# A graph network of eight layers on one core: moved seams, one-scan edge ordering with 14 early pair blocks, and 1 MB basis transfers

## The chip, the cores and the metric

One Trainium2 chip, one core of it. The metric is the device time of one execution in microseconds (us), from the profiled runs and the timed runs alike. The median of three runs of the kernel before is 1639.6 us (1638.82 to 1644.99).

## The reference, cut to what matters

1250 nodes with 512 features each, 20000 edges with a source, a destination, a type and a weight; the edges come sorted by destination. Eight layers in four blocks, each block with a residual addition and a normalization ahead of it:

```python
h = relu(layernorm(x)); x = x + RGCN(h)      # 2 layers: w[r] = sum_b att[r,b]*basis[b] (30 bases of 512x512, 2 relations)
                                             # msg = (sigmoid(h@gate[r]) * h) @ w[r], summed per destination, + h@root + bias
h = relu(layernorm(x)); x = x + CONV(h)      # 2 layers: relu(node_scale * (h@W0) + A_weight @ (h@W1) + b), then (h+x)*0.5
h = relu(layernorm(x)); x = x + SAGE(h)      # 3 layers: h@Ws_self + (A_count @ h / degree) @ Ws_neigh + b
h = relu(layernorm(x)); x = x + GAT(h)       # attention with 4 heads of 128
```

A sum over the edges of a destination is computed as a product with a dense 1250x1250 matrix, so the kernel first builds those matrices (counts by relation, weights) from the edge list.

## The kernel before, in words

**The work.** Nodes are cut into 10 tiles of 125. The edges are ordered into 100 buckets (destination tile by source tile) of 256 slots. Two buckets make a *pair*; there are 50 pairs, five for each of ten tables. For each pair DVE builds one-hot blocks ("heat", L1410 to L1413), PE multiplies them into PSUM ("pair", L729 to L735) and ScalarE empties them into the counts and weights ("empty_pair", L1070 to L1073), which are also stored to DRAM.

**Ordering (DVE, L1273 to L1321).** The edges lie as 80 rows of 250. The tile number of each node is found by nine compares (L1276 to L1278). The rank of an edge in its bucket comes from a scan over 10 x 250 elements of float32 (L1291); the last column of each row is carried to the next row by a small product on PE (L705), and the scan is run a second time with the carried starts (L1306), masked and reduced (L1308, L1309). PE turns the places to node layout (L717) and DVE copies them to `slot` (L1349).

**Scatter (POOL, L633).** 160 indirect transfers write the edge records into a table in DRAM, 20 for the first tenth, then 16 for each. POOL also loads each finished tenth back ("load_table", L625), in its own order between the scatters, two places. DVE takes a loaded table apart ("split_edges", L1380 to L1387).

**The first basis (SP, PE).** SP fetches `basis1` in 60 transfers of 512 KB into a ring of four places (L452); PE multiplies each with a small diagonal that ScalarE makes (L1094) and so sums the 30 bases for both relations (L751). Written into PE's order in this loop are the small products of the ordering and, from transfer 42 on, every fourth step a pair: five pairs in all. x is loaded by ScalarE's queue at the start (L1036).

**The second basis.** DVE sums it in 60 steps (L1345) from halves of 512 KB that SP fetches (L443): 8 early, three in each tile of the first products, 22 in the first aggregation. The first 23 steps have four places, the others two.

**The first products (RGCN0).** For each of ten tiles PE does: transposes of the next tile (L774), gate, two relation products and the self product (L780), with five pairs of the next table between them. DVE's order for a tile holds the low parts (L1421), three sums, five heats, one split and the self term (L1436).

**From there.** PE waits until all pairs are emptied, reads a flag that says whether a slower general path is needed, and waits for the next layer's weights, which POOL loads when the last self product is done (L588 to L592). Then it aggregates ten tiles (L844), while DVE does each tile's epilogue (L1559 to L1563) and after it two or three sums of the second basis. When all sums are done (`w2_ready`), PE makes the products of RGCN1, tile by tile with the transposes between. Each later layer is the same: transpose tile 0 and 1, wait for ScalarE's copy of them (L1107), products, then ten aggregations (L837 for CONV, L850 for SAGE) and an epilogue on DVE.

SP's and POOL's orders are written out by hand: an instruction that waits holds back all that stands behind it on that queue.

Of the kernel before, what the change touches and what calls it, by code (L numbers as in the profile page):

```python
# [7 lines left out]
F32 = mybir.dt.float32  # L8
# [95 lines left out]
PAIR_AT = 42  # L104


def build(nc, a, out):
    ctx = ExitStack()
    with ctx:
# [58 lines left out]
        tile_hot = arena[0:RP, 4250:4250 + NT * RC].rearrange("p (k c) -> p k c", k=NT)  # L168
        same_dst = arena[0:RP, 6750:6750 + NT * RC].rearrange("p (k c) -> p k c", k=NT)
        running = arena[0:RP, 9250:9250 + NT * RC].rearrange("p (k c) -> p k c", k=NT)  # L170
# [4 lines left out]
        starts = arena[0:RP, 12000:12000 + NT]  # L175
# [124 lines left out]
        basis_in = [sem(f"basis_in{n}") for n in range(4)]  # L300
# [127 lines left out]
        def _(sp):  # L428
# [16 lines left out]

            for n in range(NBAS):
# [5 lines left out]
                sp.dma_start(basis_ring[:, n % 4],  # L452
                             a["L0_gnn_basis1"].rearrange("(j b) i f -> j (b i f)", b=2)[j].rearrange("(p x) -> p x", p=128)[:, x0:x0 + 1024]
                             ).then_inc(basis_in[n % 4], 16)
# [99 lines left out]
        def _(pool):  # L554
# [65 lines left out]
            def load_table(t):  # L620

                pool.wait_ge(scattered[t], 16 * (columns_before(t + 1) - columns_before(t)))
                if t >= 2:
                    pool.wait_ge(table_used, t - 1)
                pool.dma_start(table[:, t % 2], table_d.rearrange("(p j) f -> p j f", p=128)[:, TILE_CHUNKS * t:TILE_CHUNKS * (t + 1), :]).then_inc(table_in[t % 2], 16)  # L625

# [59 lines left out]
        def _(pe):  # L686
# [51 lines left out]

            for n in range(NBAS):
# [7 lines left out]
                pe.wait_ge(basis_in[n % 4], 16 * (n // 4 + 1))  # L747
# [1020 lines left out]
```

## Time and profile before

| what | value |
|---|---|
| median of the runs | 1639.6 us |
| the profiled execution: its own time | 1640.54 us |
| its span | 1638.7 us |
| PE busy | 1482.7 us (90%) |
| DVE busy | 782.7 us (48%) |
| ScalarE busy | 382.3 us (23%) |
| POOL busy | 312.7 us (19%) |
| mean granted TensorE clock | 0.968 |
| moved by DMA | 136.73 MB |

A share of busy time is an average over stages with different limits; each stage has to be read for itself. PE counts matmuls, PEld their weight loads, which overlap them. The granted clock is a share of 2.4 GHz. In a timeline the number in brackets is the idle time ahead of a group and what ended it; "x16" counts the instructions of a merged group. A float32 matmul is recorded twice, so four records of L751 are the two products of one 512 KB half.

### The profile page before, as it was taken

Reading aid. Unit: us, or ns where it says so; the run is one execution under the profiler, and the core shown is the slowest. Engines: PE = TensorE matmul, PEld = TensorE weight load, DVE = VectorE, ACT = ScalarE, POOL = GpSimd, SP = SyncE. Lnnn points to the kernel's source line nnn. Section 1 sums busy time; section 2 is a strip of 40 time slices with the busy share of each in tenths; the row PEclk is TensorE's granted clock in tenths of the full one; section 3 lists DMA queues with packets and bytes.
Section 4 is the critical chain, followed back from the end, with each engine's and each line's share of the span. In section 5 each row is a group of like instructions: output and inputs, shape, how many; then the busy total and the mean of one; then the engine's idle time right before and its main releaser. Section 6 shows DMA issues by size and latency. Waiting matters only on the chain.

```text
span 1638.7 us, 14347 instructions
## 1 busy us (share of the span) xinstructions
PE 1482.7 (90%) x5653; PEld 872.5 (53%) x5653; DVE 782.7 (48%) x1102; ACT 382.3 (23%) x609; POOL 312.7 (19%) x308
## 2 busy tenths in 40 slices
PE   4888999876997999999999999999999999997676
PEld 1334555443884456864444444446646646644676
DVE  6564899684673112333211334312212213588997
ACT  1122333222212112211000100110010111326786
POOL 2578888830000001110100011000000001100000
PEclk9999999888998999999999999999999999989999
DMA  9898443333330003245300042621001002210011
GB/s 229 264 319 252 109 112 91 95 93 121 103 120 34 0 0 109 76 108 108 97 0 0 0 120 82 141 56 59 0 0 59 1 1 80 73 63 32 32 50 46
DMA packets 57114, 136.73 MB, mean 83 GB/s; under 512 B 17886, under 2 KB 29488, under 8 KB 56403
## 3 DMA queue, kind: packets, MB, share of 16 engines
q1 hardware_dynamic: 23964, 75.92, 15.3%
q0 software_dynamic: 18800, 47.76, 11.3%
q10 hardware_dynamic: 14270, 11.94, 2.8%
q8 instruction: 55, 0.90, 0.2%
q14 instruction: 25, 0.20, 0.0%
HBM read 109.33 MB, written 22.93 MB: 81 GB/s over the span
## 4 chain that ended last, share of the span: by engine, by line
PE 66%; POOL 14%; issue 8%; DVE 7%; DMA 4%; ACT 0%; SPq 0%; DVEq 0%; POOLq 0%; ACTq 0%
PE ps L780 31%; POOL edge_table L633 13%; PE ps L844 12%; PE ps L837 10%; PE ps L850 8%; DVE arena L1727 3%; DMA arena<-in_L_gnn_basis 2%; PE ps L774 2%; DMA edge_table<-arena 1%; DVE arena L1345 1%; PE ps L976 1%; PE ps L934 1%; DVE arena L1711 0%; PE ps L751 0%; PE ps L1027 0%
## 5 line engine op out<-in xcount | busy, mean ns | idle before, releaser
L780 PE MATMUL ps<-arena 128*125 128x512 f32 x1360 | 620.2, 608 | 6.3 <-ACT arena L1107 6.3
L780 PEld LDWEIGHTS ps<-arena 128*125 128x125 f32 x1360 | 252.9, 192 | 294.9 <-issue 287.5
L633 POOL DMA_INDIRECT edge_table<-arena x160 | 230.7, 1442 | 93.0 <-issue 93.0
L844 PE MATMUL ps<-z_rel,wide 125*125 125x512 f32 x800 | 188.5, 398 | 15.8 <-issue 15.8
L844 PEld LDWEIGHTS ps<-z_rel,wide 125*125 125x125 f32 x800 | 150.1, 188 | 55.0 <-issue 17.8
L837 PE MATMUL ps<-arena 125*125 125x512 f32 x400 | 172.0, 593 | 0.0
L850 PE MATMUL ps<-z_sage,counts 125*125 125x512 f32 x600 | 143.9, 400 | 5.3 <-issue 5.3
L1345 DVE SCALAR_TENSOR_TENSOR arena<-arena,att 128x1024 f32<-128x1024 f32 x116 | 142.7, 1278 | 7.0 <-DMA arena<-in_L_gnn_basis 6.7
L751 PE MATMUL ps<-arena 128*128 128x512 f32 x240 | 114.1, 622 | 32.8 <-DMA arena<-in_L_gnn_basis 32.2
L1027 PE MATMUL ps<-arena 125*125 125x129 f32 x800 | 101.2, 285 | 39.4 <-DVE arena L1727 38.9
L1107 ACT ACTIVATE arena<-ps 128x500 f32<-128x500 f32 x80 | 46.2, 585 | 371.2 <-PE ps L774 371.2
L850 PEld LDWEIGHTS ps<-z_sage,counts 125*125 125x125 f32 x600 | 111.8, 188 | 36.6 <-issue 9.2
L1559 DVE TENSOR_TENSOR arena<-ps,arena 125x512 f32<-125x512 f32 x40 | 27.7, 691 | 216.5 <-PE ps L837 113.4
L837 PEld LDWEIGHTS ps<-arena 125*125 125x125 f32 x400 | 75.2, 188 | 96.5 <-issue 96.5
L1027 PEld LDWEIGHTS ps<-arena 125*125 125x125 f32 x800 | 94.4, 194 | 46.9 <-DVE arena L1727 37.7
L751 PEld LDWEIGHTS ps<-arena 128*128 128x128 f32 x240 | 44.6, 195 | 93.9 <-issue 59.5
L1135 ACT ACTIVATE wide<-arena 125x2500 fp32r<-125x2500 uint8 x20 | 45.9, 2294 | 132.0 <-PE ps L844 129.0
L1424 DVE TENSOR_TENSOR z_sage<-ps,z_sage 125x512 fp32r<-125x512 f32 x30 | 20.7, 691 | 113.7 <-ACT z_sage L1124 113.7
L1436 DVE TENSOR_TENSOR arena<-ps,arena 125x512 f32<-125x512 f32 x50 | 34.5, 690 | 82.8 <-PE ps L780 82.8
L1421 DVE SCALAR_TENSOR_TENSOR z_rel<-ps,gates,z_rel 125x512 fp32r<-125x512 f32 x40 | 29.9, 748 | 91.9 <-ACT z_rel L1122 91.9
L1557 DVE SCALAR_TENSOR_TENSOR arena<-ps,inv_deg,arena 125x512 f32<-125x512 f32 x30 | 22.5, 751 | 98.0 <-PE ps L850 98.0
L599 POOL DMA_DIRECT2D arena<-in_L_gnn_Ws_neigh x3 | 2.3, 755 | 343.2 <-PE ps L780 343.2
(190 smaller groups left out, 1332.0 us busy)
## 6 DMA issues: line engine op xcount, KB each, us to landing
arena<-in_L_gnn_basis SPq DMA_DIRECT2D x120, 512.0 KB, 5.2
x_resid<-arena POOLq DMA_DIRECT2D x30, 250.0 KB, 2.7
adj_weight<-arena ACTq DMA_DIRECT2D x50, 122.1 KB
counts<-adj_count POOLq DMA_DIRECT2D x1, 6103.5 KB, 34.4
arena<-adj_weight SPq DMA_DIRECT2D x2, 2929.7 KB
arena<-x_resid POOLq DMA_DIRECT2D x20, 250.0 KB, 3.2
arena<-in_L_gnn_W POOLq DMA_DIRECT2D x4, 1024.0 KB, 7.2
arena<-gat_rows SPq DMA_DIRECT2D x6, 625.0 KB, 5.3
```

The source lines that it names most:

```text
L633: pool.indirect_dma_start(table_d, bass.IndirectOffsetOnAxis(slot[:, c:c + 1], 0), rec[:, c, :], None, bounds_check=last_slot, oob_is_err= ...
L751: last = pe.matmul(ps[:, bank, :], lhsT=diag[:, n // 2 % 4, :], rhs=basis_ring[:, n % 4, 512 * c:512 * (c + 1)], start=(j == 0), stop=(j = ...
L780: last = pe.matmul(bank, lhsT=hT_tile(g)[:, k, :], rhs=w(k), start=(k == 0), stop=(k == KT - 1))
L837: last = pe.matmul(bank, lhsT=adjacency[:, t, k * P:(k + 1) * P], rhs=zfull[0:P, k, :], start=(k == 0), stop=(k == NT - 1))
L844: last = pe.matmul(bank, lhsT=wide[0:P, g % 2, k, r, :], rhs=z_rel[0:P, k, r, s, :], start=(k == 0 and r == 0 and s == 0), stop=(k == NT - ...
L850: last = pe.matmul(bank, lhsT=counts[0:P, t, k * P:(k + 1) * P], rhs=z_sage[0:P, s, k, :], start=(k == 0 and s == 0), stop=(k == NT - 1 an ...
L1027: last = pe.matmul(ps[0:P, 4 * (h % 2) + t // 3, (t % 3) * (LAT + 1):(t % 3 + 1) * (LAT + 1)], lhsT=attn_t[0:P, (h * NT + k) % 2, t * P:(t ...
L1107: act.activation(hT_tile(g).rearrange("p k c -> p (k c)"), ps[:, g % 2, 0:KT * P], ACT.Copy).then_inc(hT_ready, 1)
L1135: act.activation(wide[0:P, g % 2], typed[0:P, :, :, t * P:(t + 1) * P], ACT.Copy).then_inc(widened, 1)
L1345: last = dve.scalar_tensor_tensor(w, half, coef, w, ALU.mult, ALU.add)
L1436: dve.tensor_tensor(selfs[0:P, t], bank, bias[0:P, l % 2, :], ALU.add).then_inc(zvec_out, 1)
L1727: dve.tensor_tensor(attn_t[0:P, i % 2], pos_t[0:P, i % 3], count(i), ALU.mult).then_inc(attn, 1)
```

## The change

Three things are changed.

1. **Ordering, scatter and pairs.** The tile numbers come from a multiplication and a rounding (adding and subtracting 1.5 x 2^23). The large arrays are bfloat16, the ten rows of the tile mask are made by ten compares, and the scan is run once; the ranks are summed by halving adds, and the carried starts are added afterwards by ten products over 250 elements, masked to the first run of a row. ScalarE holds x's load back until the edges are in. The table loads go from POOL's order to SP's, three within the basis loop and seven between the fetches of the second basis. 14 pairs stand in the basis loop, every second step from 32 on, and four in each of the first nine tiles; DVE builds its blocks two ahead.
2. **The first basis** is fetched in 30 transfers of 1 MB into two places of the same 2 MB ring, each freed when both halves are used.
3. **Seams.** The flag is read before the first products. PE no longer waits for the next weights ahead of the first aggregation but behind it. Within that aggregation it turns tiles of RGCN1 (tile t-2 after tile t); behind it come two self products of RGCN1 with the last two transposes. DVE does the sums of the second basis ahead of each epilogue, not behind. In the later layers the first two tiles are turned after aggregations 6 and 8 of the layer before. Waits that only the general path needs go into its branch.

The diff, cut to its core:

```diff
-PAIR_AT = 42
+PAIR_AT = 32
+PAIRS_FIRST = 14
+PAIR_TILES = 9
+HEATS_AHEAD = 2
+ROUND = 1.5 * 2.0 ** 23
+TABLES_AT = [32, 42, 52]
+def pairs_by(t):
+    return min(PAIRS, PAIRS_FIRST + -(-(PAIRS - PAIRS_FIRST) * (t + 1) // PAIR_TILES))
+def pairs_in(t):
+    return range(pairs_by(t - 1), pairs_by(t))
...
+            def load_table(t):
+                sp.wait_ge(scattered[t], 16 * (columns_before(t + 1) - columns_before(t)))
+                if t >= 2:
+                    sp.wait_ge(table_used, t - 1)
+                sp.dma_start(table[:, t % 2], ...).then_inc(table_in[t % 2], 16)
             for n in range(NBAS):
-                if n >= 4:
-                    sp.wait_ge(basis_used, n - 3)
-                x0 = 2048 * kh + 1024 * q
-                sp.dma_start(basis_ring[:, n % 4], ...[:, x0:x0 + 1024]).then_inc(basis_in[n % 4], 16)
+                if q == 0:
+                    if n >= 4:
+                        sp.wait_ge(basis_used, n - 2)
+                    sp.dma_start(basis_ring[:, n % 4:n % 4 + 2].rearrange("p n f -> p (n f)"),
+                                 ...[:, 2048 * kh:2048 * kh + 2048]).then_inc(basis_in[n // 2 % 2], 16)
                 if n >= SUMS_AT and (n - SUMS_AT) % SUMS_EVERY == 0:
                     load_basis2((n - SUMS_AT) // SUMS_EVERY)
-            for n in range((NBAS - SUMS_AT) // SUMS_EVERY, SUMS_PAIRED):
-                load_basis2(n)
+                if n in TABLES_AT:
+                    load_table(TABLES_AT.index(n))
+            for t in range(NT):
+                for i in range(SUMS_PER_TILE):
+                    if SUMS_FIRST + SUMS_PER_TILE * t + i >= (NBAS - SUMS_AT) // SUMS_EVERY:
+                        load_basis2(SUMS_FIRST + SUMS_PER_TILE * t + i)
+                    if i == 0 and t < NT - len(TABLES_AT):
+                        load_table(len(TABLES_AT) + t)
...
-                    if t and c == columns_before(t) + 2:
-                        load_table(t - 1)
-            load_table(NT - 1)
...
+            spread_firsts()
             for n in range(NBAS):
...
-                if n == 1:
-                    spread_firsts()
+                if n == 2:
+                    carry_ranks()
                     turn_fields()
-                if n == 3:
-                    carry_ranks()
-                if n == 9:
+                if n == 6:
                     sum_faults()
-                if n == 11:
                     turn_places()
-                if n >= PAIR_AT and (n - PAIR_AT) % 4 == 0:
-                    pair((n - PAIR_AT) // 4)
+                if n >= PAIR_AT and (n - PAIR_AT) % 2 == 0 and (n - PAIR_AT) // 2 < PAIRS_FIRST:
+                    pair((n - PAIR_AT) // 2)
...
+            general = overflowed(pe)
             pe.wait_ge(weights_in, 16 * loads_before(RGCN1))
...
-            pe.wait_ge(pair_act, PAIRS)
-            pe.wait_ge(split_done, splits_before(RGCN1))
-            pe.wait_ge(zvec_out, NT)
-            general = overflowed(pe)
...
-            rest_products(RGCN0)
+            pe.wait_ge(split_done, splits_before(RGCN1))
+            for t in range(NT):
+                aggregate_tile(RGCN0, t)
+                if t >= 2:
+                    transpose_tile(RGCN1, t - 2)
             pe.wait_ge(weights_in, 16 * loads_before(CONV0))
-            for t in range(NT):
-                aggregate_tile(RGCN0, t)
-            transpose_tile(RGCN1, 0)
+            for n in range(2):
+                pe.wait_ge(hT_ready, NT + n + 1)
+                self_product(RGCN1, n)
+                transpose_tile(RGCN1, NT - 2 + n)
             pe.wait_ge(w2_ready, 1)
+            pe.wait_ge(hT_ready, 2 * NT)
...
+            def transpose_ahead(l, t):
+                if t in (6, 8):
+                    transpose_tile(l, (t - 6) // 2)
             for l in LAYERS[2:]:
                 pe.wait_ge(weights_in, 16 * loads_before(l + 1))
-                transpose_tile(l, 0)
...
                 for t in range(NT):
                     aggregate_tile(l, t)
+                    if l != SAGE2:
+                        transpose_ahead(l + 1, t)
...
         def _(act):
+            act.wait_ge(edge_in, 64)
             x_rows = a["x"].rearrange("(t p) f -> p t f", p=P)
...
-            step(dve.tensor_scalar(quo, sd, float(P), None, ALU.is_ge))
-            for k in range(2, NT):
-                step(dve.scalar_tensor_tensor(quo, sd, float(k * P), quo, ALU.is_ge, ALU.add))
+            step(dve.tensor_scalar(quo, sd, 1.0 / P, 0.5 / P - 0.5, ALU.mult, ALU.add))
+            step(dve.tensor_scalar(quo, quo, ROUND, ROUND, ALU.add, ALU.subtract))
...
+            dve.tensor_copy(same_rows, same_dst.unsqueeze(1).broadcast_to([RP, NT, RC]))
+            for k in range(NT):
+                last = dve.tensor_scalar(tile_hot[:, k, :], qs_bf, float(k), None, ALU.is_equal)
+            step(dve.tensor_tensor_scan(running..., same_rows..., tile_hot..., 0.0, ALU.mult, ALU.add))
...
+            step(dve.tensor_tensor(own, running, tile_hot, ALU.mult))
+            step(dve.tensor_tensor(own[:, 0:5, :], own[:, 0:5, :], own[:, 5:10, :], ALU.add))
+            step(dve.tensor_tensor(own[:, 0:2, :], own[:, 0:2, :], own[:, 2:4, :], ALU.add))
+            step(dve.tensor_tensor(own[:, 0, :], own[:, 0, :], own[:, 1, :], ALU.add))
+            dve.tensor_tensor(rank, own[:, 0, :], own[:, 4, :], ALU.add)
+            dve.tensor_scalar(first_run, qd, qd[:, 0:1], None, ALU.is_equal)
+            dve.wait_ge(carry_ready, 1)
+            step(dve.tensor_copy(carry, ps[0:RP, 6, 128:128 + NT]))
+            step(dve.tensor_scalar(carried, tile_hot[:, 0, :], carry[:, 0:1], None, ALU.mult))
+            for k in range(1, NT):
+                step(dve.scalar_tensor_tensor(carried, tile_hot[:, k, :], carry[:, k:k + 1], carried, ALU.mult, ALU.add))
+            step(dve.tensor_tensor(carried, carried, first_run, ALU.mult))
+            step(dve.tensor_tensor(rank, rank, carried, ALU.add))
...
-            step(dve.tensor_tensor_scan(running_row, same_row, hot_row, 0.0, ALU.mult, ALU.add))
-            step(dve.tensor_tensor(running, running, tile_hot, ALU.mult))
-            step(dve.tensor_reduce(rank, running.rearrange("p k c -> p c k"), AX.X, ALU.add))
...
+            def next_heat(m):
+                if m < PAIRS:
+                    heat(m)
+                    if (m + 2) % 5 == 0 and m + 2 < PAIRS:
+                        split_edges((m + 2) // 5)
             split_edges(0)
+            for m in range(PAIRS_FIRST):
+                next_heat(m)
+                if m % 3 != 2 and m // 3 * 2 + m % 3 < SUMS_FIRST:
+                    sum_basis2(m // 3 * 2 + m % 3)
...
             for t in range(NT):
-                epilogue(RGCN0, t)
                 for n in range(SUMS_PAIRED + late * t // NT, SUMS_PAIRED + late * (t + 1) // NT):
                     sum_basis2(n)
+                epilogue(RGCN0, t)
...
+            for n in range(2):
+                self_term(RGCN1, n)
```

ScalarE's and DVE's orders follow PE's: the copies of turned tiles stand behind the widening of tile t (RGCN1) or behind the last two steps of an aggregation (later layers).

## Rows read from the trace of the kernel before

**Rows 1.** Stage table, 160 to 623.5 us: PE, PEld, DVE, ACT, POOL busy, clock, DMA.

```profile
160.00:387.00 227.00, 198.41 (x1080) 118.88 (x1080) 191.58 (x275) 73.74 (x179) 153.89 (x106) 0.92 0.40 101
387.00:400.00 13.00, 0.00 (x0) 0.01 (x1) 3.49 (x4) 3.09 (x2) 2.58 (x4) 0.66 0.61 198
400.00:412.00 12.00, 11.98 (x42) 9.53 (x43) 0.16 (x1) 0.24 (x1) 0.00 (x0) 0.80 0.01 1
412.00:495.10 83.10, 83.10 (x360) 66.54 (x359) 57.16 (x56) 18.15 (x8) 0.00 (x0) 1.00 0.36 120
495.10:505.80 10.70, 1.43 (x9) 1.19 (x8) 8.57 (x8) 0.59 (x1) 0.00 (x0) 0.74 0.14 51
505.80:623.50 117.70, 117.70 (x354) 58.14 (x352) 21.23 (x29) 25.09 (x41) 0.00 (x0) 0.98 0.00 1
```

**Rows 2.** Timeline of POOL: start us, us, engine, line, operation [idle before].

```profile
56.54 1.28 POOL L633 DMA_INDIRECT edge_table<-arena  x1 [44.50 <-issue]
...
206.76 1.89 POOL L633 DMA_INDIRECT edge_table<-arena  x1 [0.30 <-issue]
...
341.07 2.09 POOL L633 DMA_INDIRECT edge_table<-arena  x1 [0.30 <-issue]
```

**Rows 3.** Groups by line: busy us, mean ns | idle before us, releaser.

```profile
L625 POOL DMA_DIRECT2D table<-edge_table x10 | 6.2, 617 | 6.5 <-DMA edge_table<-arena 6.5
```

**Rows 4.** Chain that ended last, 340 to 402 us: start us, us, what.

```profile
341.07 6.38 DMA edge_table<-arena
...
347.74 5.01 DMA table<-edge_table
...
375.72 11.24 PE ps L780 x32
...
389.07 6.78 DMA gate_w<-in_L_gnn_gate_w
```

**Rows 5.** Timeline of DVE, the ordering stage.

```profile
12.83 0.42 DVE L1275 CAST arena<-arena 80x500 f32<-80x500 int32 x1 [12.83 <-DMA arena<-in_edge_weight]
...
13.74 5.64 DVE L1278 SCALAR_TENSOR_TENSOR arena<-arena 80x500 f32<-80x500 f32 x8
...
20.92 2.73 DVE L1286 TENSOR_TENSOR arena<-arena 80x2490 f32<-80x2490 f32 x1
...
35.57 5.36 DVE L1306 TENSOR_TENSOR_SCAN arena<-arena 80x2500 f32<-80x2500 f32 x1
...
43.97 4.51 DVE L1309 TENSOR_REDUCE arena<-arena 80x250 f32<-80x2500 f32 x1
...
51.14 0.35 DVE L1321 TENSOR_SCALAR arena<-arena 80x250 f32<-80x250 f32 x1
```

**Rows 6.** DMA issues of the first 20 us: KB each, median us to landing.

```profile
arena<-in_src SPq DMA_DIRECT2D x1, 78.1 KB, 2.4
```

**Rows 7.** Timeline of DVE in tile 2 of the first products.

```profile
213.54 0.68 DVE L1410 TENSOR_TENSOR arena<-arena,node_bf 128x1024 bf16<-128x1024 bf16 x1
...
215.73 2.47 DVE L1345 SCALAR_TENSOR_TENSOR arena<-arena,att 128x1024 f32<-128x1024 f32 x2
```

**Rows 8.** Stage table of L1410 alone: busy us (instructions), clock, DMA.

```profile
160.00:343.00 183.00, 25.68 (x38) 0.90 0.40 96
```

**Rows 9.** Timeline of PE in the basis stage.

```profile
117.92 0.39 PE L729 MATMUL ps<-arena 128*128 128x250 bf16 x2
...
119.28 7.08 PE L751 MATMUL ps<-arena 128*128 128x512 f32 x16
```

**Rows 10.** DMA issues, 60 to 150 us, then 160 to 380 us.

```profile
arena<-in_L_gnn_basis SPq DMA_DIRECT2D x54, 512.0 KB, 6.2
...
arena<-in_L_gnn_basis SPq DMA_DIRECT2D x25, 512.0 KB, 4.4
```

**Rows 11.** Timeline of PE where the third and fifth layers begin.

```profile
722.78 7.13 PE L780 MATMUL ps<-arena 128*125 128x512 f32 x16 [2.40 <-ACT arena L1107]
...
1044.29 7.13 PE L780 MATMUL ps<-arena 128*125 128x512 f32 x16 [3.12 <-ACT arena L1107]
```

More of the change, by code:

```diff
@@ L299, in build @@
         pairs_ready = sem("pairs_ready")
-        basis_in = [sem(f"basis_in{n}") for n in range(4)]
+        basis_in = [sem(f"basis_in{n}") for n in range(2)]
         basis_used = sem("basis_used")
@@ L770, in transpose_tile @@
                     pe.wait_ge(hT_ready, g - 1)
-                if l == RGCN1 and t >= 2:
-                    pe.wait_ge(gate_out, g - 1)
                 for k in range(KT):
@@ L807, in self_product, with rest_terms @@
                     last.then_inc(zvec_mm, 1)
+            def rest_terms(l):
+                if l:
+                    pe.wait_ge(agg_out, agg_before(l))
+                for t in range(NT):
+                    if rest_tiles_before(l) + t:
+                        pe.wait_ge(rest_out, rest_tiles_before(l) + t)
+                    for r in range(rels(l)):
+                        pe.wait_ge(rest_in, 16 * (rest_before(l) + t * rels(l) + r + 1))
+                        for k in range(NT):
+                            for s in range(2):
+                                rhs = z_rel[0:P, k, r, s, :] if is_rgcn(l) else z_sage[0:P, s, k, :]
+                                last = pe.matmul(ps[0:P, 6, :], lhsT=rest_slab[:, k * P:(k + 1) * P], rhs=rhs.bitcast(F32),
+                                                 start=(r == 0 and k == 0 and s == 0),
+                                                 stop=(r == rels(l) - 1 and k == NT - 1 and s == 1))
+                        last.then_inc(rest_used, 1)
+                pe.wait_ge(rest_out, rest_tiles_before(l) + NT)
             def rest_products(l):
                 with pe.If(general != 0):
[L812 to L826 removed]
+                    rest_terms(l)
             def aggregate_tile(l, t):
@@ L862, in next_pair @@
                 def next_pair(i):
-                    if t + 1 < NT:
-                        pair(5 * t + 5 + i)
+                    if i < len(pairs_in(t)):
+                        pair(pairs_in(t)[i])
                 if t + 1 < NT:
@@ L1096, in _ @@
                 last.then_inc(diag_ready, 1)
-            empty_pair(3)
+            for m in range(BASES - PAIR_AT // 2 - 4, PAIRS_FIRST - 1):
+                empty_pair(m)
             act.wait_ge(basis_used, NBAS)
@@ L1164, in _ @@
                 widen(t)
-            copy_hT(RGCN1, 0)
+                if t >= 4:
+                    copy_hT(RGCN1, t - 4)
+            for t in range(NT - 4, NT):
+                copy_hT(RGCN1, t)
             for t in range(NT):
-                if t + 1 < NT:
-                    copy_hT(RGCN1, t + 1)
                 open_gates(RGCN1, t)
@@ L1290, in _ @@
-            hot_row, same_row, running_row = (v.rearrange("p k c -> p (k c)") for v in (tile_hot, same_dst, running))
-            step(dve.tensor_tensor_scan(running_row, same_row, hot_row, 0.0, ALU.mult, ALU.add))
-            dve.tensor_copy(tails, running[:, :, RC - 1])
-            dve.tensor_copy(starts, tile_hot[:, :, 0])
-            dve.wait_ge(firsts_spread, 1)
-            dve.scalar_tensor_tensor(later_tile, ps[0:RP, 6, 0:RP], qd[:, RC - 1:RC], tri[0:RP, 0:RP], ALU.is_lt, ALU.mult)
@@ L1369, in _ @@
             dve.wait_ge(weights_in, 16 * loads_before(RGCN1))
-            for n in range(SUMS_FIRST - 4):
-                sum_basis2(n)
             dve.tensor_copy(iota2, iota_c[:, :].unsqueeze(2).broadcast_to([128, 128, 2]))
@@ L1448, in _ @@
                 dve.tensor_copy(wts[64:128, 1, 2 * q:2 * q + 2], ps[64:128, 4 - 4 * q:6 - 4 * q, :]).then_inc(combined_dve, 1)
-            heat(6)
+            for m in range(PAIRS_FIRST, PAIRS_FIRST + HEATS_AHEAD):
+                next_heat(m)
             for t in range(NT):
@@ L1605, in _ @@
                 low_part(RGCN1, t, 1)
-                self_term(RGCN1, t)
+                if t >= 2:
+                    self_term(RGCN1, t)
             add_rests(RGCN1)
```

142 lines of the change are left out of this document (63 added, 79 removed).

## The prediction, made before the changed kernel was run

> **What bounds the kernel now.** I read the stage table first. The reader should see that between 160 and 387 us, where the first products are made, PE, DVE and POOL are all busy for most of the 227 us, while the next 13 us hold no matmul at all; that the first aggregation starts at a granted clock of 0.80; and that after it PE idles again for most of 10.7 us [rows 1]. Then the timeline of POOL: 160 indirect transfers run from 56.54 to 343.16 us, one behind the other [rows 2], and the chain goes through the last of them, its landing, the load of the last table, and 34 us later the last products [rows 4]. So up to 387 us the path is: order the edges, scatter them, finish the pairs of the last table. From 387 us on the path is PE, with holes at the seams. The change works on both.
>
> The profiled execution took 1640.54 us (span 1638.7 and 1.84 around it), 0.94 above the median. I sum against 1640.54 and take off 0.94 at the end.
>
> **Part 1, ordering.** It runs on DVE from 12.83 to 51.49 us, 38.7 us [rows 5]. Removed: eight compares 5.64 and one more 0.45; two large compares at 2.73; the second scan 5.36; the large multiply at about 2.7; the strided reduction 4.51; small ones and a wait, about 2. That is 26.1. Added: two passes over 500 elements 0.9; a cast and a compare 0.7; ten compares of 250 elements, at most the 0.35 of such a pass [rows 5] each, taken as 0.25: 2.5; a copy and a multiply of 2500 bf16 elements, between the 0.68 per 1024 of the bf16 form [rows 7] (1.7) and the fp32 2.73, taken as 1.7 each; the halving adds 1.4; twelve small passes for the carried ranks at 0.35 to 0.45: 5.0; three more 0.8. That is 14.7 (11 to 18.5), so 27.3 instead of 38.7.
>
> On the copy and the ten compares, whose bf16 single-input form no row shows, the Trainium skill (VectorE: DVE Perf Modes, section "The perf-mode tier table (the rule you actually need)") puts bf16 copies and tensor_scalar at four times the plain rate. By that, an estimate from that page, they take some 2 us less and the sum would be 2 us lower.
>
> The start moves too: DVE waits 12.83 us for the edge arrays, while the first of the four landed 2.4 us after its issue [rows 6]; x no longer competes. The last is issued at about 2.9, so 5.3 to 12.8; I take 6.5, nearest to the first array's row. From the finished places to the first scatter it was 5.05 us (51.49 to 56.54), part of it PE's basis matmuls ahead in its queue; PE now reaches that point early and waits: 2. First scatter at 6.5+27.3+2 = 35.8 instead of 56.54 (bounds 31 to 49).
>
> **Part 2, scatters.** From first to last start 284.5 us [rows 2]. Nine table loads lie between, 0.62 and a 0.30 gap each, and waits of 1.9 (6.5 less the 4.6 of the last) [rows 2, 3]: 10.2. This leaves 274.3, or 1.73 per scatter. The loads move to SP's queue. Scatters slow beside DVE's wide operations (1.89 in place of 1.28 [rows 2]); DVE built 44 hot blocks in that window (38 of them after 160 us [rows 8], six earlier) and will have built about 42, so I keep the pace. Last start at 310; landing after 6.38 as before [rows 4]: 316.5.
>
> **Part 3, basis stage.** Two 1 MB places keep the 2 MB underway, but a place is free only when both halves are used. PE needs 1.77 per half and 1.36 per pair block [rows 9]. Landing of 1 MB: not below 4.4, not above twice 6.2 [rows 10]; I take 6.2, that of a queue that also had 2 MB underway. A 1 MB step then lasts (6.2+0.4+3.5)/2 = 5.05, with a pair (6.2+0.4+4.9)/2 = 5.75. After the places are turned, 26.5 steps remain, 14 with a pair: 144, plus some 4 of waiting for tables, whose loads now stand in SP's order behind the basis: end at about 184, where the products began at 160 before [rows 1]. That is later, but nine pair blocks lighter; nothing is lost as long as the scatters end last.
>
> **Part 4, first products.** A tile took 22.7 (227/10) [rows 1]; with four pairs in place of five it loses a hot block of 2.19 [rows 7]: 20.5. From 185, DVE reaches the second sum of tile 6 at about 318. There SP is the new wait: the load of the last table stands ahead of the basis half that this sum needs, so that half is issued at 317 and lands 4.4 later [rows 10], at 321. Queued behind: two sums (2.4), two hot blocks, split and self term: 11; tile 7, 20; tile 8 up to its last hot block, 7.5; on PE one pair, half a self product and the last tile, 1.4+1.8+11.24 [rows 4]. End at 375 against 386.96: **-12** (the tail behind the last scatter grows from 46 to 65, of 31 that the scatters give).
>
> **Part 5, the join.** At 387 PE waits for weights issued only then, landing at 395.85 [rows 4], and starts at 400. The wait now stands behind the aggregation and the flag is read early. What stays is the branch and ScalarE's widening: between 0 and 4.2 (400 less 395.85), taken 2.5: -10.5. The 12.0 us of 42 matmuls at 0.80 become about 9.5 at full clock [rows 1]: -2.5. **-13.**
>
> **Part 6, the second seam.** After the aggregation PE is busy 1.43 of 10.7 us, waiting for the last basis-2 sums. They now come ahead of each epilogue and two self products (3.5 each, from 11.24 for three and the gate [rows 4]) run there. Idle 9.3 falls to about 1, for the copy of the last transposed tile (2.4 at most [rows 11]); the clock of 0.98 over 117.7 us [rows 1] gives 2 more: **-10.5**. The transposes put into the aggregation only move. The sums' cover is the aggregation (95 us for 22 sums of 2.4 with landings of 4.4 in two places, about 78); without it up to 9 returns.
>
> **Part 7, later seams.** The waits of 2.40 and 3.12 for a copied tile [rows 11] go, as tile 0 is turned during the aggregation: **-5.5**. Late next is the second tile's copy, needed only a tile's products later.
>
> Sum: -12-13-10.5-5.5 = -41; 1640.5-41 = 1599.5, less 0.9: **1598**.
>
> **Rivals.** (a) *The 1 MB places starve PE: slower.* If landing grows with size to 12.4, steps cost about 8.5, the basis stage ends at 264, and eight tiles of 20.5 and a tail of 22 put the end of the products at 452: +65, less the 29 of parts 5 to 7, is +36, 1676. It decides from a landing of about 9.6 on, where that end passes 416. For it: 6.2 under load against 4.4 [rows 10]. Against: as many bytes underway, longer runs per row. Chance 0.04. The Trainium skill (DMA: Bandwidth & Descriptors, section "Anatomy of one DMA — SWDGE (gpsimd) path") fits a transfer as 2.0 us plus bytes at 436 GB/s; by that estimate 1 MB lands in 4.4 and this rival is all but out, though that row was of the other issue path and no run here shows it yet.
> (b) *Only the wait moves.* If the first scatter comes at 48, or the pace is 1.81, the larger tail eats the gain and the products end at 387 as now: -29, 1611. For it: PE and DVE now meet the tables in order in the basis stage. Chance 0.23.
> (c) *The seams close half*: branch, flag and late sums keep 12 of the 24 of parts 5 and 6: 1610 to 1614. Chance 0.09.
> (d) *More*: scatters from 31, no stall in tile 6, products end at 362: 1585. Chance 0.11.
> (e) *The change doesn't do what it says*: SP's new order delays tables by some 29, all cancels: 1640. Chance 0.03.
>
> **How the numbers follow.** The forecast has 0.50. Within 0.5% (8 us, about what a measurement of this kernel can tell) lies (e), 0.03; slower (a), 0.04; the rest, 0.93, is faster. The range 1580 to 1618 reaches over (b), (c) and (d) and the bounds of the first scatter.
>
> **What the profile after would show.** Right: first scatter near 36, last near 310, no table loads on POOL; a wait in tile 6 for a basis half behind the last table; products end near 375; no 13 us hole; first aggregation at clock near 1; under 2 us idle after it; no wait ahead of the third and fifth layers. Wrong if 1 MB lands after 9 us, if scatters run over 1.8 each, or if DVE's sums end behind the aggregation.

## The result, and the profile after

The changed kernel takes 1623.1 us (median of four runs, 1621.3 to 1627.9) against 1639.6 for the kernel before: a ratio of 0.990, 95% interval 0.987 to 0.993. It is faster, as forecast, but by 16 us where 42 were forecast (1598), and outside the stated range of 1580 to 1618. The profiled execution took 1621.3 us, span 1619.4.

First the page: one line of its first part and the chain by engine.

```profile
PE 1478.1 (91%) x5653; PEld 867.4 (54%) x5653; DVE 773.9 (48%) x1119; ACT 382.6 (24%) x609; POOL 294.6 (18%) x298
...
PE 73%; DVE 14%; issue 6%; DMA 6%; ACT 1%; ACTq 0%; SPq 0%; DVEq 0%
```

POOL is gone from the chain, in which the scatters stood before [rows 4]. The stage table of the kernel after, with stretches cut where its own stages end (columns as in [rows 1]), and POOL's timeline at the first and at the last scatter:

```profile
44.00:97.00 53.00, 41.63 (x88) 16.56 (x88) 18.99 (x41) 7.94 (x23) 42.63 (x35) 0.97 0.81 249
97.00:215.00 118.00, 84.09 (x344) 42.63 (x344) 52.78 (x87) 24.24 (x68) 96.07 (x72) 0.87 0.63 188
217.00:399.00 182.00, 172.47 (x936) 100.96 (x936) 171.76 (x238) 66.30 (x153) 76.57 (x52) 0.98 0.42 115
399.00:496.00 97.00, 97.00 (x434) 77.55 (x434) 68.95 (x67) 24.20 (x18) 2.69 (x4) 1.00 0.39 137
496.00:506.00 10.00, 9.28 (x34) 4.86 (x33) 2.22 (x4) 1.85 (x4) 0.00 (x0) 1.00 0.00 0
506.00:609.00 103.00, 103.00 (x295) 49.35 (x293) 19.86 (x27) 19.42 (x31) 0.00 (x0) 1.00 0.00 1
609.00:1619.00 1010.00, 949.71 (x3479) 565.93 (x3477) 409.78 (x595) 229.47 (x293) 63.09 (x108) 0.98 0.21 57
```

```profile
42.92 1.28 POOL L660 DMA_INDIRECT edge_table<-arena  x1 [30.40 <-issue]
...
307.62 1.49 POOL L660 DMA_INDIRECT edge_table<-arena  x1 [0.30 <-issue]
```

Both seams of [rows 1] are closed: no hole between products and aggregation, clock 1.00 in it, 9.28 of 10 us busy behind it where PE did 1.43 of 10.7. The loss lies ahead of them. The basis stage ends at 214.6 us (before: 157.3; forecast: 184), and in its second half PE works only 84 of 118 us, at a mean clock of 0.87. The products therefore end at 399.2, 12 us later than before, not 12 earlier. The scatters did not hold them: the last one starts 33 us earlier than before [rows 2], near the forecast 310. From 217 us on VectorE is busy for 171.8 of 182 us, so what comes late into the products stays late.

Why PE stands still in that half is seen on three engines between 124 and 148 us. SP's timeline (each entry is an issue), then VectorE's, then PE's:

```profile
129.43 0.33 SPq L480 DMA_DIRECT2D arena<-in_L_gnn_basis  x1
129.81 0.51 SPq L472 DMA_DIRECT2D table<-edge_table  x1
147.79 0.33 SPq L480 DMA_DIRECT2D arena<-in_L_gnn_basis  x1
```

```profile
117.10 0.69 DVE L1459 TENSOR_TENSOR arena<-arena,coef_bf 128x1024 bf16<-128x1024 bf16 x1
137.10 0.23 DVE L1426 CAST node_bf<-table 128x40 bf16<-128x40 f32 x1 [19.32 <-DMA table<-edge_table]
...
138.30 2.48 DVE L1393 SCALAR_TENSOR_TENSOR arena<-arena,att 128x1024 f32<-128x1024 f32 x2
140.70 0.68 DVE L1456 TENSOR_TENSOR arena<-arena,node_bf 128x1024 bf16<-128x1024 bf16 x1
```

```profile
130.53 1.98 PE L776 MATMUL ps<-arena 128*128 128x512 f32 x4 [1.12 <-DMA arena<-in_L_gnn_basis]
143.03 0.60 PE L753 MATMUL ps<-arena 128*128 128x250 bf16 x2 [10.52 <-DVE arena L1459]
```

Table 1 is issued behind basis transfer 42, and SP comes to it only when PE has used block 39, at 129.4 us. The next thing that PE does is pair 4, behind block 40. That pair needs hot block 4, the one-hot block ("heat") that VectorE (DVE) builds for it, and on VectorE hot block 4 stands behind the split of table 1. So the table is issued when it is already due: landing 7.3, split 1.2, a sum 2.4, the hot block 2.2, and PE has stood for 10.5 us. Meanwhile it uses nothing, so SP issues no basis for 18 us. The same comes back with table 2, where PE waits 6.4 us, and on a smaller scale with table 0, where it waits 1.9.

### The profile page after: what moved, and what is told of

Same layout as the page of the kernel before. It is cut to its first block, busy times and chain, and to the rows that moved or that the text cites. A ratio compares the mean times of both kernels' runs of the same rounds, so it can differ in the third digit from the quotient of the medians.

```text
span 1619.4 us, 14328 instructions
## 1 busy us (share of the span) xinstructions
PE 1478.1 (91%) x5653; PEld 867.4 (54%) x5653; DVE 773.9 (48%) x1119; ACT 382.6 (24%) x609; POOL 294.6 (18%) x298
## 4 chain that ended last, share of the span: by engine, by line
PE 73%; DVE 14%; issue 6%; DMA 6%; ACT 1%; ACTq 0%; SPq 0%; DVEq 0%
PE ps L800 32%; PE ps L868 12%; PE ps L861 11%; PE ps L874 9%; PE ps L776 5%; DMA arena<-in_L_gnn_basis 4%; DVE arena L1393 4%; DVE arena L1779 3%; PE ps L794 2%; DVE arena L1459 1%; DVE arena L1456 1%; DMA table<-edge_table 1%; DVE arena L1458 1%; PE ps L1013 1%; DVE z_rel L1467 1%
## 5 line engine op out<-in xcount | busy, mean ns | idle before, releaser
L800 PE MATMUL ps<-arena 128*125 128x512 f32 x1360 | 610.6, 599 | 0.0
L800 PEld LDWEIGHTS ps<-arena 128*125 128x125 f32 x1360 | 249.1, 189 | 282.8 <-issue 282.5
L660 POOL DMA_INDIRECT edge_table<-arena x160 | 217.7, 1361 | 78.9 <-issue 78.9
L776 PE MATMUL ps<-arena 128*128 128x512 f32 x240 | 125.2, 665 | 39.6 <-DMA arena<-in_L_gnn_basis 33.0
L1064 PEld LDWEIGHTS ps<-arena 125*125 125x125 f32 x800 | 95.7, 196 | 45.6 <-DVE arena L1779 36.4
L1482 DVE TENSOR_TENSOR arena<-ps,arena 125x512 f32<-125x512 f32 x50 | 34.5, 690 | 84.1 <-PE ps L800 84.1
L753 PE MATMUL ps<-arena 128*128 128x250 bf16 x200 | 39.9, 281 | 28.0 <-DVE arena L1459 27.7
```

The costliest lines, as they stand in the source:

```text
L776: last = pe.matmul(ps[:, bank, :], lhsT=diag[:, n // 2 % 4, :], rhs=basis_ring[:, n % 4, 512 * c:512 * (c + 1)], start=(j == 0), stop=(j = ...
L800: last = pe.matmul(bank, lhsT=hT_tile(g)[:, k, :], rhs=w(k), start=(k == 0), stop=(k == KT - 1))
L1064: last = pe.matmul(ps[0:P, 4 * (h % 2) + t // 3, (t % 3) * (LAT + 1):(t % 3 + 1) * (LAT + 1)], lhsT=attn_t[0:P, (h * NT + k) % 2, t * P:(t ...
```

## The experiments

The first theory was that the place of the table loads in SP's order cost the missing time. Two rivals stood against it: the two 1 MB places starve PE, or 14 pair blocks are too much for the stage. The results of the change and of all twelve runs, in us. *Stage end* is the end of the last basis matmul, *products end* the start of the first aggregation matmul. *Waits* are PE's for the basis and for hot blocks (30 to 220 us), and VectorE's for halves of the second basis, which its sums read (165 to 400 us).

| kernel | first, last scatter | stage end | products end | PE: basis, hot | VectorE: sums | time, ratio to before (95%) |
|---|---|---|---|---|---|---|
| the change | 42.9, 307.6 | 214.6 | 399.2 | 33.0, 18.8 | 0 | 1623.1, 0.990 (0.987 to 0.993) |
| early_tables | 46.1, 311.3 | 189.7 | 389.1 | 33.6, 0 | 18.0 | 1607.2, 0.981 (0.977 to 0.984) |
| half_mb_ring | 41.2, 310.0 | 181.6 | 368.4 | 9.4, 17.2 | 6.4 | 1591.5, 0.971 (0.969 to 0.974) |
| five_pairs | 44.0, 307.5 | 178.4 | 406.4 | 35.7, 2.3 | 0 | 1629.2, 0.994 (0.991 to 0.996) |
| seams_only | 58.6, 339.0 | 161.0 | 383.0 | 10.0, 3.4 | 3.6 | 1609.9, 0.983 (0.980 to 0.987) |
| half_mb_early | 41.0, 305.8 | 170.9 | 383.8 | 13.5, 0.8 | 31.6 | 1607.9, 0.981 (0.977 to 0.985) |
| paired_release | 41.0, 310.7 | 177.7 | 389.7 | 24.9, 0.8 | 30.7 | 1611.3, 0.980 (0.975 to 0.986) |
| half_mb_early_places | 37.4, 304.0 | 168.2 | 383.2 | 2.7, 2.2 | 34.5 | 1606.9, 0.979 (0.975 to 0.982) |
| places_early | 36.4, 301.2 | 219.4 | 403.6 | 27.5, 21.1 | 0 | 1621.9, 0.988 (0.984 to 0.991) |
| three_early | 43.2, 309.8 | 194.3 | 378.9 | 34.4, 0 | 4.7 | 1600.1, 0.974 (0.972 to 0.976) |
| half_mb_three_early | 41.8, 311.4 | 173.2 | 371.6 | 13.6, 0.8 | 14.1 | 1593.1, 0.970 (0.968 to 0.972) |
| half_mb_pool_tables | 41.0, 315.8 | 171.8 | 370.4 | 13.9, 0.8 | 3.9 | 1591.8, 0.970 (0.968 to 0.973) |
| half_mb_late_split | 41.5, 311.8 | 171.0 | 361.9 | 13.5, 0.8 | 7.5 | 1581.6, 0.962 (0.961 to 0.964) |

**early_tables: the loads moved ahead.**

```diff
-TABLES_AT = [32, 42, 52]
+TABLES_AT = [26, 36, 46, 56]
```

> The change with the first table loads issued earlier (behind basis transfers 26, 36, 46 and 56 in place of 32, 42 and 52), nothing else. Theory (the stage is held by the place of the table loads in SP's queue: the split of table u stands behind block 5u-2, ahead of the block that lets SP get to the load): PE's waits of 10.5 and 6.4 us and the slow refills behind them go, the basis stage ends at 185 to 195 in place of 214.5, the products end at 370 to 380 in place of 399, and the time is 1593 to 1604 us. Rival 1 (the two places of 1 MB starve PE by themselves) and rival 2 (14 blocks in the stage cost what their own work costs): the stage still ends at 207 or later, 1615 to 1622 us.

PE's waits for hot blocks are gone and the stage ends 25 us earlier, as the theory had it. The products, though, end only 10 us earlier (389.1, forecast 370 to 380), and the time, 1607, lies between the two forecasts. PE's waits in the stage, of the change and then of early_tables:

```profile
PE ps L776 <- DMA arena<-in_L_gnn_basis: 33.0, 19, 6.2
PE ps L753 <- DVE arena L1459: 18.8, 3, 10.5
```

```profile
PE ps L776 <- DMA arena<-in_L_gnn_basis: 33.6, 19, 8.6
PE ps L794 <- DVE arena L1498: 2.8, 1, 2.8
```

What took 15 us back is in VectorE's waits from 190 to 400 us, and in SP's timeline of the same kernel:

```profile
DVE arena L1393 <- DMA arena<-in_L_gnn_basis: 18.0, 5, 8.8
```

```profile
296.16 0.33 SPq L472 DMA_DIRECT2D table<-edge_table  x1
296.55 7.59 SPq L464 DMA_DIRECT2D arena<-in_L_gnn_basis  x3
```

The edit moved one thing too many. With four tables in the stage, each later table stands one tile earlier among the loads of the sums. SP waits for that table's scatters until 296, and again until 313.8, and the halves queued behind it are not issued: the first goes out at 296.55, and VectorE, which stands 8.8 us for it, goes on at 301.3.

**three_early: the same without that side effect.** `TABLES_AT = [26, 36, 46]`.

> As early_tables, but with three loads moved (behind transfers 26, 36 and 46) in place of four, so that in the product tiles each table keeps the place in SP's queue that it has in the change. Theory (with four, each table 4+t stands one tile earlier among the loads of the sums, SP waits for its scatters there, and VectorE waits 18 us for the sums behind): VectorE waits less than 9 us for the sums, the stage still ends at 186 to 192 us, the products end at 372 to 380 in place of 389, and the time is 1592 to 1601 us. Rival (the scatters bind the products from here on, wherever the loads stand): the products end at 385 to 390, 1603 to 1609 us.

As the theory says in the main: the wait for sums falls to 4.7, the products take 184.6 us again (the change: 184.6) and the time is 1600.1; only the stage, at 194.3, ends 2 us past its range. Moving three loads ahead by six blocks is worth 20 us of the stage, of which 18.8 are PE's waits for hot blocks, and 23 us of the time.

**half_mb_ring: the finer ring alone.**

```diff
-if q == 0: wait_ge(basis_used, n - 2); dma 1 MB into places n % 4, n % 4 + 1
+wait_ge(basis_used, n - 3); dma 512 KB into place n % 4
```

> The change with the first basis fetched again in 60 transfers of 512 KB into four places, nothing else. Theory (place of the table loads): the loads still stand behind transfers 32, 42 and 52 and the waits stay; the finer ring gives back up to 6 us behind each, so the stage ends at 203 to 214 and the time is 1611 to 1622 us. Rival 1 (two places of 1 MB starve PE): the stage ends at 185 to 195, 1593 to 1604 us. Rival 2 (the work of the 14 blocks): 1617 to 1622 us.

Here the theory was too narrow. The stage ends 33 us earlier, below even rival 1's forecast, though the tables still come late (17.2 us of waits for hot blocks). PE's waits for the basis fall from 33.0 to 9.4 us, so rival 1 holds too. PE's waits in the stage of half_mb_ring:

```profile
PE ps L753 <- DVE arena L1459: 17.2, 3, 7.7
PE ps L776 <- DMA arena<-in_L_gnn_basis: 9.4, 6, 4.4
```

Two causes act in one stage, and their gains do not add up: 20 us by the tables alone, 33 by the ring alone, 41 by both (half_mb_three_early, below).

**paired_release: which side of the large transfer costs.** The halves land one by one, but two are issued together and only when both places are free; the tables are those of early_tables.

```diff
-if n >= 4: wait_ge(basis_used, n - 3)             # half_mb_early
+if n >= 4 and q == 0: wait_ge(basis_used, n - 2)
```

> Tables early, 60 transfers of 512 KB that land by halves, but two at a time are issued and only when both places of the pair have been used, as the 1 MB transfers are. Theory (what the 1 MB ring costs is that its next transfer starts only when a whole MB has been used): PE still waits 20 us or more for the basis, the stage ends at 180 to 190, the time is 1598 to 1607 us. Rival (the landing of one large transfer is what costs): PE's waits fall to about 10 us as with four places, the stage ends at 162 to 172, 1582 to 1592 us.

PE's waits stay above 20 us, as with the theory, but the stage ends at 177.7, between both forecasts, and the time, 1611.3, is above both, since the four early tables hold the sums here too (30.7 us). Against 170.9 (half_mb_early) and 189.7 (early_tables), 7 of the 19 us come from the release by pairs and 12 from the landing in one piece: PE may not begin on the first half until the second is there.

**half_mb_early, half_mb_early_places: both corrections, and earlier places.** half_mb_early joins the finer ring and the four early tables. In the other one PE also turns the places earlier:

```diff
-if n == 6: sum_faults(); turn_places()
+if n == 3: sum_faults(); turn_places()
```

> Both corrections together: the first basis in 60 transfers of 512 KB into four places, and tables loaded behind transfers 26, 36, 46 and 56. Theory (two causes in the basis stage, and behind them the scatters, whose last one starts near 310 us whatever the stage does): the stage ends at 162 to 172 us (181.6 with the finer ring alone, 189.7 with the early tables alone), but the last table cannot land before 314, VectorE's rest behind it stays, the products end at 358 to 368 and the time is 1582 to 1592 us. Rival (the two gains add up in the time): 1575 us or less.

> As half_mb_early, and the sum of the faults and the turning of the places set on TensorE behind basis block 3 in place of block 6, so that they are not queued behind the basis transfer of block 4. Theory (the scatters set the end of the products once the stage is short): the first scatter starts at 34 to 39 us in place of 42.9, the last at 301 to 306, and the time is 4 to 8 us below that of half_mb_early. Rival (VectorE's work in the product tiles is the bound, not the scatters): the same time as half_mb_early within 2 us.

The stage ends at 170.9 as expected, yet the products end at 383.8 and the time is 1608, 16 us *more* than with the finer ring and the late tables, and outside both forecasts. VectorE's wait for the sums, 31.6 us, is the largest of all runs but one. My reading is that the faster PE and VectorE run ahead of the scatters, the longer SP stands at a table with the sums' halves behind it; half_mb_three_early below, which moves one table fewer, bears it out (14.1 us, 1593.1). Earlier places move the first scatter to 37.4 and gain 1 us, less than the intervals, so the theory of the scatters fails here. The rival's number came, but not by its reason, VectorE's work: VectorE stands 34.5 us in wait for the sums.

**places_early: the same move in the change itself.**

> The change with the sum of the faults and the turning of the places behind basis block 3 in place of block 6, nothing else. Theory (in the change itself the tables wait for SP's queue and not for the scatters): the first scatter starts at 34 to 39 us in place of 42.9 and the last some 5 us earlier, but the stage still ends at 212 to 217 and the time is 1619 to 1624 us. Rival (the late first scatter is part of the miss): 1612 to 1617 us.

No gain in the time, as the theory says: the first and the last scatter start 6 us earlier, and nothing comes of it. The stage ends at 219.4, 2 us past its range and 5 later than in the change, because PE now reaches the small products before VectorE has its part ready:

```profile
PE ps L734 <- DVE arena L1359: 5.8, 1, 5.8
```

**half_mb_three_early, half_mb_pool_tables, half_mb_late_split: the queue.**

The first has the ring of half_mb_ring and the tables of three_early. The second has that ring, and its tables go back to POOL:

```diff
-sp: load_table(t)                                  # all ten, behind basis and sum loads
+pool: if t and c == columns_before(t) + 2: load_table(t - 1)
```

> 60 transfers of 512 KB into four places, and three tables early. Theory: the stage ends at 167 to 173 us in place of the 181.6 of half_mb_ring; the last table still waits for the last scatter near 308 and stands ahead of the loads of the sums on SP, so the products end at 364 to 370 as with half_mb_ring and the time is 1586 to 1593 us, 15 us or more below half_mb_early. Rival 1 (the shorter stage comes through): products at 355 to 360, 1577 to 1583 us. Rival 2 (early tables are bad by themselves): 1600 us or more, as half_mb_early.

> 60 transfers of 512 KB, and the tables loaded from POOL's queue behind the third scatter of the next table, as the kernel before does it; SP has none. Theory: no wait in the stage, which ends at 165 to 175 us; ten loads cost POOL about 1.2 us each, so the last scatter starts at 318 to 325 us; the sums are not queued behind a table any more; the products end at 366 to 376 and the time is 1588 to 1599 us. Rival (the place of the loads on SP was the better one): 1600 us or more.

With three tables early the stage ends 8 us before that of half_mb_ring, and the time, 1593.1, is the same within the intervals; both rivals fall. The products end at 371.6, just past the theory's range: the sums wait 14.1 us for halves behind the tables. Tables on POOL, as before the change, give 1591.8, no different, in the range of the theory; the ten loads delay the last scatter by 4 to 6 us, where 318 to 325 was forecast (315.8), and free SP's queue, but VectorE then waits 18.5 us for tables. The last run changes the order of that queue itself, from half_mb_three_early:

```diff
-if (m + 2) % 5 == 0: split_edges((m + 2) // 5)     # behind hot block 5u-2
+if (m + 1) % 5 == 0: split_edges((m + 1) // 5)     # right ahead of hot block 5u
-if i == 0: load_table(3 + t)                       # behind the tile's first sum load
+if i == 2: load_table(3 + t)                       # behind its third
```

> As half_mb_three_early, with two orders changed: the table of a product tile stands behind the tile's third sum load on SP in place of its first, and a table's split stands right ahead of the block that reads it (behind block 5u-1, not 5u-2). Theory (the last table holds the sums queued behind it): VectorE has a whole tile more to do before it needs the last table, the products end at 355 to 362 us and the time is 1575 to 1585 us. Rival (the split is then late for the pair, PE waits for heats instead): as half_mb_three_early or slower, 1586 us or more.

The products end at 361.9 and the time is 1581.6, both as the theory says and the time the lowest measured: 3.8% below the kernel before, where the change has 1.0%. SP's timeline around the last table of this run:

```profile
291.69 9.29 SPq L464 DMA_DIRECT2D arena<-in_L_gnn_basis  x3
316.14 0.33 SPq L472 DMA_DIRECT2D table<-edge_table  x1
316.51 9.48 SPq L464 DMA_DIRECT2D arena<-in_L_gnn_basis  x3
```

The three halves of that tile are out before SP begins to wait for the scatters. Two orders were changed at once, and no run tells what each of them is worth.

**five_pairs: fewer blocks in the stage.**

```diff
-PAIR_AT = 32; PAIRS_FIRST = 14; TABLES_AT = [32, 42, 52]
+PAIR_AT = 50; PAIRS_FIRST = 5; TABLES_AT = [42, 46]
-if m % 3 != 2 and m // 3 * 2 + m % 3 < SUMS_FIRST: sum_basis2(m // 3 * 2 + m % 3)
+if m < 4: sum_basis2(4 + m)                        # sums 0 to 3 ahead of split_edges(0)
```

> The change with 5 blocks in the basis stage in place of 14 (from n = 50; tables 0 and 1 loaded behind transfers 42 and 46; the first eight sums are all still in the stage), so that every product tile carries five blocks. Theory: no wait for tables either, so the stage ends at 168 to 178; the tiles take 22 to 23 us in place of 19 by VectorE's work, the products end at 380 to 395, and the time is 1602 to 1617 us, more than with 14 blocks and early tables. Rival 2 (14 blocks in the stage cost their work in full there): the products end no later than with early tables, and the time is as short or shorter. Rival 1 (the 1 MB places starve PE): the stage ends at 190 or later.

The stage ends at 178.4, 0.4 past what was expected, but the products take 228 us and the time is 1629. I had forecast 1602 to 1617: the ten tiles take 22.8 on average, in the range named, and that is 228, which I had added up too low. Rival 2 falls: against three_early, nine more blocks in the stage save 29 us.

**seams_only: the kernel before with parts 5 to 7**, that is, the hunks of the diff on the flag, the weights, the transposes, the two self products and the late sums, and no other.

> The kernel before with the moved seams alone (the overflow flag read ahead, the waits behind the flag and the weights moved, the transposes of the next layer set between aggregation tiles, two self products ahead of the second basis, the late sums ahead of the epilogue). Theory: the parts on the seams were right in the forecast (13 + 10.5 + 5.5 = 29 us), so 1608 to 1616 us, less than the change itself takes. Rival: the seams gain only because the products end later in the change and what they wait for is then already there; alone they give 15 us or less, 1625 to 1640 us.

1609.9, as the theory says; its profiled span, 1608.3, is 30.4 below that of before, of which 4.0 lie ahead of the end of the products (383.0, before 386.96). The seams alone beat the whole change by 13 us (0.6% by the ratios, whose intervals just touch): what the other parts did to the front of the kernel was a loss.

## Why the prediction was wrong, point by point

**Part 1, right in size, with a wait missed.** The ordering starts at 6.56 (forecast 6.5). Its last step, 0.35 us at 40.63, ends at 40.98: 34.4 us, or 27.4 without a wait of 7.05, forecast 27.3. From there to the first scatter it takes 1.9 (forecast 2). VectorE's timeline of the change:

```profile
6.56 0.42 DVE L1318 CAST arena<-arena 80x500 f32<-80x500 int32 x1 [6.56 <-DMA arena<-in_edge_weight]
...
8.97 0.81 DVE L1326 COPY arena<-arena 80x2500 bf16<-80x2500 bf16 x1
9.70 2.83 DVE L1328 TENSOR_SCALAR arena<-arena 80x250 bf16<-80x250 bf16 x10
...
19.46 1.45 DVE L1339 TENSOR_TENSOR arena<-arena 80x2500 bf16<-80x2500 bf16 x1
...
32.62 0.42 DVE L1364 TENSOR_TENSOR arena<-arena 80x250 f32<-80x250 f32 x1
40.08 0.16 DVE L1366 TENSOR_REDUCE arena<-ps 128x1 f32<-128x4 f32 x1 [7.05 <-PE ps L734]
...
40.63 0.35 DVE L1369 TENSOR_SCALAR arena<-arena 80x250 f32<-80x250 f32 x1
```

The bf16 copy of 2500 elements took 0.81 where I had 1.7 from the two-input form. The Trainium skill (VectorE: DVE Perf Modes, section "The perf-mode tier table (the rule you actually need)") had put it at about that, and here the trace agrees with the page. For the ten compares, of 250 elements each, nothing was gained: they took 2.83 where I had 2.5, so that of the 2 us less worked out from the page 0.6 came. What I missed is the wait: I had PE early at the small products that VectorE needs. But PE stood in order at block 4, whose transfer was issued at 21.4 and took 10.6 us to land, while x was loading, and VectorE waited 7.05 us. So the first scatter came at 42.9, not 35.8. Block 7, from which I had counted the rest of the stage, began at 41.3 in place of 36; places_early shows that taking VectorE's wait off changes nothing by itself, since PE waits in its stead.

**Part 2, right, in part by luck.** From first to last start 264.7 us, 1.66 each (forecast 274.3 and 1.73); last start 307.6 (forecast 310). The last start came so near because a start 7 us too late and a run 10 us too short nearly cancel.

**Part 3, the step that failed:** "plus some 4 of waiting for tables, whose loads now stand in SP's order behind the basis: end at about 184". I had seen the order and did not follow one table through it; three_early shows 20.4 us in that place (214.62 less 194.25). A second term of the same part was also too small. Without pairs a 1 MB step took 4.8 (53 us for the 88 matmuls of eleven steps; forecast 5.05), but with a pair 6.3 (three_early: 120 matmuls, 15 steps, from 100.89 to 194.25; less 4.8 for the first, 14 with a pair), not 5.75. The issues of three_early from 98 to 195 us (KB each, median us to landing) show a landing of 7.0 there, where I had 6.2:

```profile
arena<-in_L_gnn_basis SPq DMA_DIRECT2D x14, 1024.0 KB, 7.0
```

With 7.0 in place of 6.2 my own step comes to (7.0+0.4+4.9)/2 = 6.15, most of the difference. The sum: 184, +16.4 for tables, +8.1 for 14 steps of 0.58, -3.1 for the 12.5 others, +5 for the start is 210.4 of 214.6; the last 4 us no run takes apart.

The sentence "nothing is lost as long as the scatters end last" failed with it: the scatters no longer ended last. The last one started at 307.6, and SP came to the last table only here:

```profile
332.21 0.37 SPq L472 DMA_DIRECT2D table<-edge_table  x1
```

Rival (a), the starved PE, was right in kind. Its condition, a landing of 9.6, did not come (the median of all thirty was 6.6), but I had read off it only when it would turn the sign. My steps of 5.05 and 5.75 had PE waiting for the basis in them; what I had not worked out is the price against four places: the two of 1 MB cost 21 us of the stage (three_early and half_mb_three_early, 194.3 and 173.2). (The rival's own sum, 264 and eight tiles of 20.5 and 22, gives 450, not 452; nothing hangs on it.) The stage tables of these two, from 44 to 98 us:

```profile
44.00:98.00 54.00, 42.28 (x87) 17.09 (x88) 25.26 (x56) 7.43 (x23) 43.64 (x35) 0.94 0.75 240
```

```profile
44.00:98.00 54.00, 48.01 (x120) 20.30 (x121) 29.32 (x61) 12.38 (x30) 43.34 (x36) 1.00 0.94 300
```

With the same 2 MB of places the core's transfers together move 240 GB/s with two and 300 with four. The Trainium skill (DMA: Bandwidth & Descriptors, section "Rules for kernel authors") advises at least 1 MiB per transfer for the most bandwidth. In this ring the measurement says otherwise: with a fixed memory, larger transfers mean fewer underway, PE may not begin before the whole of one has landed, and a place is refilled only once the whole of it has been read (12 and 7 us by paired_release).

**Part 4.** From the end of the stage to the end of the products it took 184.6, less than the 191 forecast: the wait of tile 6 behind the last table did not occur, since the late stage gave the scatters time. In half_mb_three_early, where the stage ended at 173, that wait is there (14.1 us). End of the products: forecast 375, measured 399.2, which is 30.6 later by Part 3 and 6.4 earlier by this one.

**Parts 5 to 7, right.** From the end of the products to the end of the span it takes 1220.2 us, before 1251.7 (from 386.96): 31.5 gained, forecast 29. The join has no gap (forecast 2.5). Behind the aggregation PE idles 0.7 (forecast 1). The later seams give 5.2 (before, 1015.2 from 623.5 on, now 1010 from 609.4 on), forecast 5.5, and the waits ahead of the third and fifth layers are gone; but the wait before the last SAGE aggregation grew from 1.6 to 6.0:

```profile
1343.61 2.72 PE L874 MATMUL ps<-z_sage,counts 125*125 125x512 f32 x6 [6.03 <-issue]
```

No run took this wait apart, and why it grew stays open.

So the forecast of 1598 nearly was the time of three_early (1600.1): the change as I had read it, but with its tables issued in time. That it came so near is partly luck: there the stage ended 10 us later than forecast and the products took 6 us less. Rivals (b) and (e) named the direction, a front that eats what the seams give, and (e) even the queue. (b) says that PE and VectorE meet the tables in order in the basis stage, but its conditions, a first scatter at 48 or a pace of 1.81, did not come (42.9, 1.66); neither had one table's way through SP's order. Of the three signs of being wrong that I had named, scatters over 1.8 and sums that end behind the aggregation did not come; 1 MB landed after more than 9 us only at the start, as the last section says. The miss came where I had named no sign.

## What to carry to other kernels

When a load moves into another queue, follow one instance through that queue by its own conditions: which use by which consumer lets the queue get there, and does that consumer already wait for the load? Where ring memory is fixed, price a larger transfer by what is underway and by when a place is free, not by bytes per second. And when a late stage is repaired, look at once for what waits next: here the repaired stage handed the end to the next entries of the same queue, and the last 11.5 us came with a new order of that queue and of what reads from it.

## What the runs showed of the hardware that was not expected

The landing of 1 MB differed from stretch to stretch of the change: a median of 9.3 us for the six issued before 45 us, 5.5 from 44 to 97 us, and 7.1 from 98 to 213. In the first of them x is loading, in the last ScalarE's stores of finished pairs and more halves for the sums are underway; that these are the reason is not shown. The shortest of all thirty took 4.9, so the estimate of 4.4 in rival (a) was reached by none. A table of 40 KB took anything from 1.7 to 7.8 us to land, and the size of the transfers ahead of it does not tell which: tables 0 and 2 took 6.7 and 7.2 us in three_early, behind 1 MB, and 6.5 and 7.8 in half_mb_ring, behind 512 KB.

PE's own instructions ran slower right behind its waits for hot blocks. In the change the 250-column matmuls of a pair took 0.27 us until 127 us, and right behind the wait of 10.5 us

```profile
143.43 0.41 PE L756 MATMUL ps<-arena 128*128 128x250 bf16 x1
```

The granted clock was 1.00 from 115 to 130 us, 0.50 from 143 to 146, which is 1.2 GHz of 2.4, and 1.00 again from 147 on; pair 4 took 2.5 us there where pair 3 had taken 1.4. It was 0.50 too from 183 to 187 us, behind the wait of 6.4 us, and from 109 to 112, shortly after that of 1.9 us. So the late tables cost more than the waits themselves; the mean clock of that half of the stage, 0.87 (three_early from 98 to 195 us: 0.95), has it in it.
